# A two-layer decoder on one core: head maxima handled in two groups of eight, six layer norms moved to the vector engine, and new instruction orders

### What is the reference?

```
x = x + L0_attn(layernorm(x))            # 16 heads of 8, rope, softmax       (chain s1)
x = x + L0_xattn(layernorm(x), ctx)      # 16 heads, keys and values from ctx (s2)
x = x + L0_ffn(layernorm(x))             # 8 decision trees of depth 7        (s3)
x = x + L1_attn(layernorm(x))            # 16 heads, top 32 scores of a row   (s4, x, g, s4t)
x = x + L1_xattn(layernorm(x), ctx)      # one head, tanh of a joint product  (e)
x = x + L1_ffn(layernorm(x))             # dense attention (d) and routed attention (r, m)

def _layernorm(x, axis=-1, eps=1e-05):
    m = jnp.mean(x, axis=axis, keepdims=True)
    v = jnp.var(x, axis=axis, keepdims=True)
    return (x - m) / jnp.sqrt(v + eps)
```

### What was edited?

The maxima of s1 and s2 are split, turned and sent in two groups of eight heads, each with its own tile, semaphore count and DMA; the split has four GpSimd operations for a group where it had five for all heads. The projection of the values ("v") stands behind both groups in the list of steps. The second scores of heads 0 to 7 wait for the first group's DMA alone. The norms of batch 0 in s1, s2, s3 and s4, and those of the last batch in e and r, have their reciprocal root and normalised tile made on the vector engine. All five engines get new orders.

```diff
-    steps += [("s", u) for u in range(H)] + [("v", 0), ("split", 0), ("nT", 0), ("max", 0)]
+    for g in range(2):
+        steps += [("s", u) for u in range(g * SHARE, (g + 1) * SHARE)] + [("split", g), ("nT", g), ("max", g)]
+    steps += [("v", 0)]
...
     # sp
-                        sp.wait_ge(s["nT_made"], b + 1)
-                        sp.dma_start(h.qs[0][96:99, :, :].rearrange("p h n -> p (h n)"), h.nT[0:96, :]).then_inc(s["maxed"], 16)
+                        sp.wait_ge(s["nT_made"], 2 * b + i + 1)
+                        sp.dma_start(h.qs[0][96:99, i * SHARE:(i + 1) * SHARE, :].rearrange("p h n -> p (h n)"), h.nT[0:6 * SHARE, i, :])\
+                            .then_inc(s[("maxed0", "maxed1")[i]], 16)
...
     # pool
+                    if b == 0:
+                        return
                     pool.wait_ge(sig["stats_done"], b + 1)
                     y, shift = scale_and_shift(mv, ln)
...
+                        nm = h.nmax[:, i * SHARE:(i + 1) * SHARE, :].rearrange("p h a -> p (h a)")
+                        parts, rest = h.nparts[:, i], h.nd[:, i]
+                        pool.wait_ge(s["nmax_made"], b * H + (i + 1) * SHARE)
+                        if b:
+                            pool.wait_ge(s["nT_done"], 2 * b + i - 1)
+                        step(pool.tensor_copy(parts[:, 0, :], nm))
+                        step(pool.tensor_tensor(rest, nm, parts[:, 0, :], ALU.subtract))
+                        step(pool.tensor_copy(parts[:, 1, :], rest))
+                        pool.tensor_tensor(parts[:, 2, :], rest, parts[:, 1, :], ALU.subtract).then_inc(s["nmax_split"], 1)
...
     # vector
+                def normalise(b, mv, ln, xn):
+
+                    v1, y, y2, shift = (ln[:, i, :] for i in range(4))
+                    follow(v.tensor_scalar(v1, mv[:, :, 1], 1.0, EPS, ALU.mult, ALU.add))
+                    follow(v.tensor_scalar(y.bitcast(I32), v1.bitcast(I32), -0.5, float(0x5F3759DF), ALU.mult, ALU.add))
+                    for i in range(3):
+                        follow(v.tensor_tensor(y2, y, y, ALU.mult))
+                        follow(v.tensor_tensor(y2, y2, v1, ALU.mult))
+                        follow(v.tensor_scalar(y2, y2, -0.5, 1.5, ALU.mult, ALU.add))
+                        follow(v.tensor_tensor(y, y, y2, ALU.mult))
+                    follow(v.tensor_tensor(shift, mv[:, :, 0], y, ALU.mult))
+                    for kt in range(2):
+                        ins = v.tensor_scalar(xn[:, kt, :], X[:, 2 * b + kt, :], y[:, kt:kt + 1], shift[:, kt:kt + 1], ALU.mult, ALU.subtract)
+                    return ins
...
-                        if b and i == 0:
-                            v.wait_ge(s["nmax_split"], b)
+                        if b and i % SHARE == 0:
+                            v.wait_ge(s["nmax_split"], 2 * b + i // SHARE - 1)
...
+                        if b == B - 1:
+                            v.wait_ge(back["e"]["dve"], e_dve("stats", b))
+                            v.wait_ge(back["e"]["pe"], e_pe("t", b - 1))
+                            normalise(b, e_mv, e_ln, e_xn).then_inc(back["e"]["dve"], 1)
...
     # tensor
-                        if i == 0:
-                            pe.wait_ge(s["maxed"], (b + 1) * 16)
+                        if i % SHARE == 0:
+                            pe.wait_ge(s[("maxed0", "maxed1")[i // SHARE]], (b + 1) * 16)
```

```diff
-    "dve": ("!%$$$$$$$$######!#!%%%%%%%%%%%%%%%%%#%%%%%&&&&&&&&&&&&&&%&&/12&&&!44444&&&&44&&&&&4&&&&6666666666666666/12
+    "dve": ("!%$$$$$$$$!##%%&&&&&&&&&&&&&&&&%%%%%%####%%%%%%%%%##%%%%%!/12&&44444444&&&&&&&&&&&&&&6666666666666!666/12
...
-    "pe": ("#$(tt#$tt&&&&&&&&&&&&&&&&t7*t,t,,,t-,,,,.-,,,,.,-,,,.(-.t01#ttt&&3&4&&&&&&&&&&&&&tt*$,,,,666-666
+    "pe": ("#$+tt&&&&&&&&&#&&)&&&&&,$,,,):-,,,,t-,,,,..-,,,,t-..t01+tt#3&&4&&&&&&&&&&)&&&&$,,,,t)-6,6,66
```

More of the change, by code:

```diff
@@ L24 @@
 UNITS = B * H
+SHARE = H // 2
 BPAIRS = B // 2
@@ L142 @@
[L142 to L150, removed]
@@ new lines @@
+    "sp": ("!!!!!!!!2%%%**%%%25*55*99%%%**555K9KK92%%%5552*9*9%%%**KKK2%%%55*59*9KKK%%%555*299*KKK5559%2%%9**KKK2555V99VKKKV55599KKKVVKKVKVs"
+             "sVssssss"),
+    "pool": ("!H2$A%%%!(($%/%%!666666666666666645(55($7%7%%/!26666666666666666(>(4EEE5EEEEE55KKK7/$7%2QQ6666666666666666Q%QRQQQQ%4QQQQ5R55(>(R"
+             "7!QQQQAQQRQQ7QQRQ$/%EQ%QQE%EEEEEEQQQQRRQQ(QQQR(2Q6666666666666666QQQQRQQQQRHQQQQR>!QQQKQRQQQQRKAQQQQRQQQQRQQQQR$QQQQ%MR/QQQ%%QEE"
+             "E45K55(RQQQQER7EQQ(EEE7QQRQQQQRRQQQQQQQQRQQQQ!QQQQRR2Q/666666666666QQ>QRQQQHRQRQQQQKQQQQKRKQQQQRAQQQQ6R66$QQQQ%%RQQQ4E5%EE55QE6("
+             "2QQEE6666666666666667RQQ76ERE(QQQQMQQQRRQQQQQRQQQRQRQQQQQQQR>QRQQQQQQQQHRQQQQRQQQQ/RKKQQQQRK!QQQ4RQQQQQ55QQQQRR5QQQ$%R7QAQQQRQQQ"
+             "QQR7%%EEEEE2QQQ66666666666666(REEQQER(QQQMQQQQRRQQQ>6QQQQQRQQQQHQRR6QQQQQQQAQQQQR/RQQQQKRKRQQQQQQQQR4QQQQ5RKEQEQQ5EEQQE5QQQRE7ER"
+             "QQQQE7RVQQQQMRQQXRQQQRQQQRQQQ266666666666666QQQQQ66RVRQQQQRQQQQHQQQX>RQQQQQKRKRQQQQRQQQQ^QQQQRAQcRQ4QQQQQQRec5QQQQRVXEEE5E5EQQQQ"
+             "MeREEQQQQEcRQQQQH7ReKRQQQQcQQQQ7RQQQQReQQQQR^QQQQRKQQQQcRKKQQQQ>RecQQQQRQeQQQRcQQQQRecQQQQRVQQQeRQ^QQRQQQQQQcRXRecQQQQMecQQQQRAQ"
+             "QQQRecQQQQRVEEEEEQQQQEERQQQEeRQRQQ^QQQQQQRRQQQQcXHcRQQaKQQeKKVQiRQQQecXQQQQReQQQQRcQQQQmRMeQQQQR^QQQQRcQQQRQecQQQRQecQQQQiRVVQQQ"
+             "QRecQQQmRQiQQQQe^QQQQRRQQQcRQQQQQmRecRQQQQeXQQRQcaiQRQQQQec^^emRcMecXiaecemciecmaeciecmiecem"),
@@ new lines @@
+    "dve": ("!%$$$$$$$$!##%%&&&&&&&&&&&&&&&&%%%%%%####%%%%%%%%%##%%%%%%!/12&&44444444&&&&&&&&&&&&&&6666666666666!666/12&&&&&&&&&&>&&&&&&@A!CD"
+             "CCCCCCCGH666666666666/666612QQQQQQQQQQ&Q&&&&&&&&&&&&&>&&Q66666666666666@QQQAQ66QQQ!QQQCQQDQ/CCCCCCCQQQQQ1&&&&&&&&&&&&&QQGQH&&&2Q"
+             "QQQQQQQQQQQQQ>QQQQ@QQQAQQQQQQQQQQQQQCQ/QQQMDQQCCCCCCCQQ&&&&&&&&&&&&&&&QQ1QQQ66666&666!QQ66666666QQQQQQQQQQQQQQQQQQQGQ2/HQQQQQ>Q1"
+             "QQQ@OA2QQQQQQQQQQQQQQQ!QQQQQQCQDCCCCCCCQ&&&&&&&&&&&&&QQ&Q66666M66666666666Q&Q&QQQQQQQQQQQGQQQQQQHQQQQQQQ>QQQQQQQQQ@QQQQQ/QQAQQQQ"
+             "QOQ1QQQQQQQQQQQQQQ666666666666666QQQQQC6QDQCCCCCCC2M&&&&&&&&QQQ&&QQQQ&&&&&&GQQQQQQQHQQQ>QQ@QQQQAQQQQQQQQQQQQQQ/QQQQQQQQQQC1QQOQQ"
+             "QQDQCCQCCCCCQQQQQQQ6666666666666V6Q66QQQMQQQQQQQGVH2QQQQQZQQQQQQQ]Q^QQQQQQQQQ>QQQQQZQQ@QOQQQQQVQQQQAQQcQQQQQd]Qe^QcCQQDdQeCCCQVQ"
+             "cCQMQQQQCQQQQCQGQHCdQec66666666666666Q66QQQQdQQQQQeQQQQQQQQQQQcQQQd>QQOceQQZQQQdQeQQhcQQQQdQecQ]@QQQ^QAQdQeQQQQQZQQcQQQhdV]e^cQQ"
+             "QdMceQQQQQOdQecQQCQQQdDeCCCCCCCQQQQQQQQQQQQQQQQQQGcQQQHZQdcVQQeahQQQdiQce]QQQQiQd^ceQQQQQQQdMQeZQQQQQnQ]Q^OcQQQhdQecpQQQQdVceQsQ"
+             "QQQdQceQQiQQQQdQeQQnQQQZpQQQQQcQQsQQdQceQQnhiQQdpQeQQcQQQ]dQe^cadseQQQicnhMdecOVpdceadZise]c^dnepcsdhcinepdsecadiencpdsenhps"),
@@ new lines @@
+    "act": ("$C4#%%%+#),$,,,):-,,,,-,,,,.%.-,,,,-..%0+#355)$,,,%,)-,,,.,5-%,,,,8-,..8,,,;;;;%%-<.;;;;0+<;;;;==<;=;;;<=3)?,,,4B,)-,,DCC5CCCC5C"
+             "C,,.-,,,,IJK.-:,,K,,#8-..$0;;5;;%K<8;;L;;+<;;==%3QQQ;QR;4<;;%;;S:<5==QQQQ55QQQQR)?R8,,,,)QQQQS-,,,,R-#.S,B,,.QQQQ,RS$-,,,,8QQQQR"
+             "-..%DC%CC0SCCCCC%QQQQQQQQRST);;;;QQSR<=;;;;QU;;<;;,Q=,,R,SQQQQR<;;;;QQQQR<+==TS,I-SQQQQ,J?KR)QQQQS#,.URKSQQQQ,-R,T,,S,:UQQQQRSQQ"
+             "QQ3-,,,,.BR.-QQKQS.$SQLT%URQQQ4%%QSDCCCQQQQ555R)N0RQQQQCCSR+C8CCQ),;Q;,QQ,S,;RSQQQQ;-,R,,S,8<-,,,,QQQQQQQQ,,R-.S;;;T;QQQQ,R,<;S;"
+             ";U;-...R=<;S;;=QQQ;TQ<==R0Q#QQQSS?UQQQRIQR3JKQQQQSSRQQQQKKTRSQQQQR$+:SQQQQB%QQQQU%4RRDCC5C55CS%)CCCCSTUQQQQ8QQQR;QS,,,,;;R;)8QQQ"
+             "S<-;;;,Q,=,RSQQQQ;S,LRQQQ<Q;;;=;RTSQQQN;Q<R;-S;;QQQQSR.<UQQQQ==,,,,.?SR-.,,,:QQQQQRQQ,TSIQRS-S.QQQQQQQQUR0JK3KRQQQQKS4QQQQR#S5R5"
+             "TSQQQQR+UQQQQR$SQQQQ%%%5S8TLBQQQQ;RSUR;QQQQDCCSCC8;;S<RCCCC)=QQQQQRS;QQQ;;);<;;;;R,<;;;;QQQQ,S<==TR=S,,QQQQS?3RQQQQ-,,,,.,-,QQQQ"
+             ",USR,-,RQ,,T,SUIQQQRQJ-..QQQSR.QQQSQBKQKRQQQKRSSTN0SQQQQRUQQQQ4:R55SS5QQQQRDCCTCUQQQLCCCCQCSQQQQ8RQQQQR;;;;SSR;<QQQQW8R;QQQSQ;;R"
+             ";;<STXYQQQQRZ;QQQ[S;SQR=QQQQ=<;;R;;U=SQQQQTRSWQQX<=QQ3NSIR?QQQQJQQQQKYRZKUSRQQQQR:STQQQSQSRQQ_Q[`UQcRSQB4QQQRSdQQQQcTKU5LfRSQQQQ"
+             "55dDCCCCScCQQQQRgCCfRgNWSSQQQQQQQQdTcRR8IS;;QQQQfRd;;QQQQRS<U8gQQQQ;;;S;JRSQQQQ<;;;;==TR<;;;;f_KS<QQQcQSQQQQ=RXKK=RdUgQQQQScSRYT"
+             "Z?fQQQQdSgQQQ`RQcfgRQQQQU[dcRSSfQQQQSRdWgQQQTQfRXYgZ_QQQQSc[QQQQRSURdCcLfQQQQdcSgNfRQQQQSgRdcBQQQQTSUfRSQQQQdDCSCCCgRCCCWQQQQSQQ"
+             "QRQRfTQQQQSRS_`QQQQ`acRgQQQQXSYZUdcSIRJQQ[KKTUQQSbKfdcRgQQQQjkRllfSQQQQdcSWRXYgSQQQQLTfURdQQQQgmZRSN[QQQQfngo_RQQQQcSRSdQQQcqQfr"
+             "RdQQQcSgQTRfQQQQSdcRjW`gklQQQlQSfRQQQQSdmgSUQQQQnXoYRZqfrgR_[`aSQcQQQQQQTRjSQkllRUdcQQQQmSnRfSoQQQQdgqTRScrQQQQfRdgScQQQQjfUgdkl"
+             "lbf_RgSmcST`anUdNcofjdcWgqXrYfdZgk[llcfjmdngobf_q`acrgklldmcnojqfrdckgllfdmbgncojqfrdkllgfmgnoqr"),
@@ new lines @@
+    "pe": ("#$+tt&&&&&&&&&#&&)&&&&&,$,,,):-,,,,t-,,,,..-,,,,t-..t01+tt#3&&4&&&&&&&&&&)&&&&$,,,,t)-6,6,66,6.6,666-66,66,,,666-8,..8,,,;;;;-<."
```

(100 more changed lines are left out.)

45 lines of the change are left out of this document (removed).

### Where does the old version spend its time?

The page is one execution under the profiler, slowest core; times in us unless marked ns, Lnnn a source line. Parts: engine busy times, 40 slices in busy tenths (PEclk is TensorE's granted clock), DMA queues, the critical chain, the costliest instruction groups (busy, mean ns, idle before and its releaser), DMA issues.

```text
span 1397.5 us, 25931 instructions
## 1 busy us (share of the span) xinstructions
PE 1111.4 (80%) x7616; PEld 748.8 (54%) x7616; DVE 1138.6 (81%) x4070; ACT 809.8 (58%) x2063; POOL 796.3 (57%) x1542
## 2 busy tenths in 40 slices
PE   2569898997788678658866776888798898889997
PEld 1334464464554455335535454756676566667775
DVE  4523356999999989999999999999999999985431
ACT  0134455567648656655676555758567576765553
POOL 3323455475654753556446547865766676656642
PEclk8586888698879869868887867989999899999999
DMA  5022123110210130022003000100100000000000
GB/s 173 2 27 31 19 36 53 14 24 15 37 24 3 27 46 2 7 44 24 2 22 105 2 5 24 27 5 21 54 5 1 12 17 9 5 6 4 5 9 8
DMA packets 51755, 33.40 MB, mean 24 GB/s; under 512 B 6240, under 2 KB 50016, under 8 KB 51104
## 3 DMA queue, kind: packets, MB, share of 16 engines
q1 hardware_dynamic: 51616, 31.76, 11.4%
HBM read 11.42 MB, written 1.05 MB: 9 GB/s over the span
## 4 chain that ended last, share of the span: by engine, by line
DVE 36%; PE 30%; POOL 13%; issue 9%; ACT 7%; DMA 3%; SPq 3%; DVEq 0%; POOLq 0%; ACTq 0%
DVE f_rest L1045 12%; DVE f_m L1042 11%; DVE f_s_nmax L848 6%; PE f_ring L1625 4%; SPq L514 3%; PE f_ring L1615 2%; DMA f_s_ks<-f_s_parts 2%; PE f_ring L1410 2%; PE f_ring L1444 2%; ACT f_s_pt L1122 2%; POOL f_prob L776 2%; PE f_ring L1403 2%; PE f_held L1500 1%; PE f_ring L1627 1%; PE f_pT L1759 1%
## 5 line engine op out<-in xcount | busy, mean ns | idle before, releaser
L1045 DVE MATCH_REPLACE8 f_rest<-f_m,f_rest 128x256 f32<-128x256 f32 x768 | 307.9, 408 | 0.0
L1042 DVE MAX8 f_m<-f_rest 128x8 f32<-128x256 f32 x768 | 284.2, 411 | 0.0
L776 POOL TENSOR_TENSOR f_prob<-f_prob,f_prest 128x512 f32<-128x512 f32 x128 | 162.8, 1272 | 106.1 <-ACT f_prest L1333 103.4
L848 DVE TENSOR_REDUCE f_s_nmax<-f_ring 128x2 f32<-128x512 f32 x256 | 157.4, 680 | 47.6 <-PE f_ring L1410 47.2
L1122 ACT ACTIVATE f_s_pt<-f_ring 128x512 f32<-128x512 f32 x256 | 141.3, 610 | 38.6 <-PE f_ring L1434 30.8
L1410 PE MATMUL f_ring<-f_s_ks,f_s_qs 72*128 72x256 bf16 x512 | 122.9, 353 | 31.6 <-DMA f_s_ks<-f_s_parts 13.6
L1333 ACT ACTIVATE f_prest<-f_rest,f_negmax 128x256 f32<-128x256 f32 x256 | 117.0, 512 | 29.3 <-DVE f_rest L1045 17.1
L1326 ACT ACTIVATE f_prob<-f_pS,f_negmax 128x256 f32<-128x256 f32 x256 | 107.9, 480 | 44.6 <-POOL f_negmax L773 26.5
L1759 PE MATMUL f_pT<-ident,f_prob 128*128 128x128 f32 x512 | 96.4, 320 | 32.4 <-POOL f_prob L776 21.8
L1434 PE MATMUL f_ring<-f_s_qs,f_s_ks 99*128 99x256 bf16 x512 | 97.5, 300 | 24.2 <-ACT f_s_pt L1122 11.9
L773 POOL TENSOR_SCALAR f_negmax<-f_m 128x2 f32<-128x2 f32 x128 | 25.1, 196 | 141.3 <-DVE f_rest L1045 134.3
(11 more groups left out here) (285 smaller groups left out, 2640.6 us busy)
## 6 DMA issues: line engine op xcount, KB each, us to landing
f_s_qs<-f_s_parts SPq DMA_DIRECT2D x96, 64.0 KB
f_s_ks<-f_s_parts SPq DMA_DIRECT2D x96, 64.0 KB
f_s_qs<-f_s_parts SPq DMA_DIRECT2D x96, 32.0 KB
f_s_ks<-f_s_parts SPq DMA_DIRECT2D x96, 32.0 KB
f_d_w<-in_dense_w SPq DMA_DIRECT2D x1, 1280.0 KB, 6.5
f_m_w<-in_mosa_w SPq DMA_DIRECT2D x1, 1280.0 KB, 6.9
f_s_w<-in_w SPq DMA_DIRECT2D x3, 384.0 KB, 4.3
f_win<-in_win SPq DMA_DIRECT2D x1, 1024.0 KB, 7.3
```

Source lines behind the costliest of these rows:

```text
L776: pool.tensor_tensor(prob[:, n % 2], prob[:, n % 2], prest[:], ALU.subtract).then_inc(unit["p_made"], 1)
L848: v.tensor_reduce(h.nmax[:, i, :], bank(c, b, "s", i)[:], AX_X, ALU.max, negate=True).then_inc(s["nmax_made"], 1)
L1042: v.max(m8[:, at, qt, rnd, :], src[:, qt, :]).then_inc(chain["topk"], 1)
L1045: ins = v.match_replace(rest[:, at, qt, :], m8[:, at, qt, rnd, :], src[:, qt, :], LOW)
```

### How long did it take before?

| | |
|---|---|
| median time | 1398.59 us |
| profiled execution | 1400.09 us, span 1397.5 us |
| TensorE | busy 1111.4 us (80%), 7616 matmuls |
| vector engine | busy 1138.6 us (81%) |
| scalar engine | busy 809.8 us (58%) |
| GpSimd | busy 796.3 us (57%) |
| chain that ended last | vector 36%, TensorE 30%, GpSimd 13%, issue 9%, scalar 7% |

### What happened to the run time?

The edit saved 1.0% of the run time.

The kernel takes 1383.42 us (median of four, 1381.47 to 1385.32) beside 1397.11 us for the kernel before: ratio 0.9899, 95% interval 0.9877 to 0.9922. Measured again beside the experiments it is 1385.35 us against 1397.5 us, ratio 0.9915 (0.9896 to 0.9934). It is faster by 12 to 14 us, inside the forecast range, but the forecast of 22 us was too large by more than half.

What follows compares the result with a forecast made beforehand. The vector engine was taken as nearly full from about 245 us until the tail. Savings of 9, 5, 3 and 8 us sum to 25, 22 kept: 1376 us, range 1357 to 1394 with 8 chances in 10.

Steps and rivals of the forecast that it cites:

- The first scores wait 9 us too long: Opening, before the first reduction of scores: waits of 5.44 us for GpSimd and 4.31 us for TensorE mostly go, 9 us.
- Two groups save 5 us in the first attention and 3 in the second: Opening: the first group's maxima run under the second eight scores, the second's under the first exponentials; 5 and 3 us saved.
- A norm on the vector engine saves 2.8 us: First norms: 5.8 us on GpSimd against an estimated 3 us on the vector engine, 2.8 us saved each time.
- 8 us of that lies on the path: Four first norms and two in the tail: 8 us of their saving counted on the path.
- The sum of the opening: All savings, tail norms included: 25 us, of which 22 were kept because other chains end next to these.
- What comes out of the opening moves the whole full stretch forward: Full stretch: the vector engine idles before it, so what the opening loses should move all of it forward; 22 us kept.
- its sentence on the other side: Full stretch: in-order queues wait, 1 to 2 us for each of sixteen attentions, giving 1408 us; chance of slower 0.09.

### Why was the prediction right about the opening's sum and half too large at the end?

**The main cause.** The kernel is 12 to 14 us faster because its opening is 26.2 us shorter: the top-k search, which fills the vector engine from there on, starts at 195.3 instead of 221.5 us. About half of that is lost again while the search runs. From the first round to the last it took 1052.3 us before and 1061.4 and 1064.6 us in two profiles after, 9 and 12 us more; between the medians some 13 to 15 us are missing. The tail is 0.7 to 0.9 us shorter. How early the search starts does not set the time by itself: with the first four norms back on GpSimd it starts 14.5 us later than with the whole change, and the kernel is no slower.

**"The first scores wait 9 us too long": right at the first scores, half of it at the search.** The first reduction started 11.5 us earlier, at 38.10 instead of 49.58 us. As a change by itself, this order of the opening put on the old kernel made it 6 us faster (0.9955), with the search starting 4.5 us earlier.

**"Two groups save 5 us in the first attention and 3 in the second": right at the first place, too small for the whole.** With the second pass made to wait for both groups in the opening's four attentions (three batches of the first, one of the second) it started 5.2 us later in the first batch, at 52.48 instead of 47.27 us, 9.8 us later in the second and 16.4 in the third. The search started 18.2 us later and the kernel was 7 to 9 us slower (0.9964 against 0.9899 and 0.9915). The prediction priced one batch of each attention; the opening runs four, one behind the other.

**"A norm on the vector engine saves 2.8 us": 2.2 measured.** From the statistics to the finished tile the first norm takes 3.6 us (4.86 to 8.44), against 5.8 us on GpSimd. The estimate from two small operations was 0.6 us short.

**"8 us of that lies on the path": wrong in both halves.** With the first four norms back on GpSimd the search started 14.5 us later, so the tiles are waited for; yet the timed comparison shows no loss (0.9891 against 0.9899 and 0.9915). The stretch was 6.7 us shorter there; the rest is not shown. In the tail the two norms are worth 13 us to the new order in the profiles and 6 to 8 us in the time: with them on GpSimd the tail took 136.0 us instead of 123.0. But the old order had hidden them, with a tail of 123.7 us. So against the kernel before they only pay for the new order of the tail, and 0.7 us is left.

**The sum of the opening was right by luck.** 25 us were added up, some of it for the tail, and 26.2 were measured in the opening alone. But the new orders without the shortened ways brought 5.3 us, and the two groups and the norms together 20.9 (a start of 216.2 against 195.3 us): the first part was put too high and the others too low.

**"What comes out of the opening moves the whole full stretch forward": right for a plain delay, wrong for this change.** A pure delay of the vector engine at the start put the search 16.1 us later and the time 14.35 us up, with stretch and tail unchanged. The step that failed is the one that took the stretch to stay as it was: 25 us summed, 22 kept, 26.2 gained, and 9 to 12 given back in the profiles. The prediction had a cost in the stretch only in its sentence on the other side, put down to two turns of maxima per attention, 16 us or more in all. That does not explain it: with the new orders and both turns, but the first four norms on GpSimd, the stretch was 1054.7 us, and with the last two norms there too and no overlap in the opening 1051.3 us, at most 2.4 us more than before in these executions.

**Where the 9 to 12 us are lost.** The vector engine's work in the stretch is the same (1003.1 and 1004.9 us busy). It waits 19.4 instead of 10.5 us for TensorE's scores of the first two attentions. In the new orders this wait goes with the place of the first four norms: 18.7 to 22.2 us in five profiles with them on the vector engine, 12.5 and 10.9 us in two with them on GpSimd. The wait in the stretch, with a plain delay put into the opening, with the second pass made to wait, and with all six norms on GpSimd:

```profile
DVE f_s_nmax L890 <- PE f_ring L1459: 21.7, 17, 2.6
DVE f_s_nmax L887 <- PE f_ring L1456: 18.7, 17, 2.3
DVE f_s_nmax L884 <- PE f_ring L1441: 10.9, 13, 2.6
```

In the first two the search starts at 211.4 and 213.5 us, in the third at 216.2, so the long wait does not come from the early start of the search. Why norms of batch 0 should lead to longer waits far behind them, though no order of the vector engine, TensorE or the scalar engine differs there, was not found; it stays open.

**The orders alone carry nothing.** With all six norms on GpSimd and no overlap in the opening the kernel took 1.0100 of the time before. The search started 5.3 us earlier, but the tail was 12.5 us longer. Norms back alone gave a start of 209.8 us, overlap taken out alone 213.5 us, both together 216.2 us: the overlap is worth 6.4 us without the norms and 18.2 with them, the norms 2.7 without the overlap and 14.5 with it, so their worths can't be added.

### What carries over to other kernels?

Cut the span at the place where the bounding engine fills up, and price a change in the opening, the full stretch and the tail separately; time taken out of an opening counts in full only if the stretch behind it keeps its length, so measure that length too, and let the whole time decide: here a start of the search 14.5 us later cost nothing. A plain delay put in the same place is a cheap test of how much the end feels. When an order has been laid out for a change, undoing one part of it shows what that part is worth to the new order, not what it brought over the old one: hold both against the kernel before.

### What did the runs show of the hardware?

A chain of dependent operations on 128x2 elements costs about 0.20 us a step on the vector engine (4.86, 5.06, 5.27 us) and 0.28 us on GpSimd (5.05, 5.33, 5.61 us), although the operations themselves take 0.16 to 0.17 and 0.19 to 0.20 us: part of the gain is the shorter way to the next operation. The Trainium skill, "GPSIMD Engine Reference", section "Elementwise — side-by-side cycle accounting", gives GpSimd two software dispatch hops for an instruction where the vector engine has one. The trace agrees in direction.

A wait in the tail can cost more than itself. In the kernel with the last norms on GpSimd, TensorE did nothing for 4 us while the norm held GpSimd's queue, and the next 12 us it worked at a granted clock of 0.50, which is 1.2 instead of 2.4 GHz:

```profile
1316.00:1320.00 4.00, 0.00 (x0) 0.00 (x0) 0.00 (x0) 0.00 (x0) 3.67 (x5) 0.93 0.01 2
1320.00:1324.00 4.00, 3.26 (x12) 2.27 (x12) 0.62 (x2) 0.08 (x1) 1.60 (x2) 0.50 0.00 0
...
1328.00:1332.00 4.00, 4.00 (x24) 3.60 (x21) 0.46 (x2) 2.11 (x6) 1.60 (x2) 0.50 0.00 0
```

The change's whole tail runs at 0.95. The Trainium skill, "TensorE: Matmul & The Clock Gate", section "What's actually happening", says that the gate follows how busy the engine has been. This trace agrees. But a stall is not the only thing behind such a fall: in the old kernel with only the opening's order changed, where no norm of the tail was moved, TensorE was busy without a gap from 1300 us on, and the clock was 0.50 all the same from 1320 to 1328 us, in a tail of 129.6 us:

```profile
1320.00:1324.00 4.00, 4.00 (x25) 3.25 (x24) 0.51 (x2) 2.48 (x9) 2.93 (x4) 0.50 0.00 0
```
